# Two products of layer 2 in one VectorE instruction of 2048 columns

### What does this kernel compute?

```python
e = stack([tbl_f[ids[:, f]] for f in range(24)], axis=1)       # [2048, 24, 16]
Xk = X0 = e
for W in (W0, W1, W2):                                          # 64 outputs each
    Wr = W.reshape(24, Xk.shape[1], 64)
    Xk = einsum('bfd,bhd,fho->bod', X0, Xk, Wr)
    outs.append(Xk.sum(axis=2))
h = concatenate(outs + [dense_ctx], axis=1)                     # [2048, 208]
h = relu(h @ W_top1 + b_top1); h = relu(h @ W_top2 + b_top2)
return h @ W_top3
```

### What does the change do?

One instruction now makes two products, for neighbouring blocks h and h + 1 of the same fields. The fields are read twice through a broadcast view, the two blocks and the two buffers lie side by side. The instruction waits for both blocks and both buffers, and its end raises the count of products by two.

```diff
-            def product(q, s):
+            def two_products(q, s):
                 n, h = 3 * q + s // HGS, s % HGS
+                z = (STEPS * q + s) % NZ
                 if STEPS * q + s >= NZ:
-                    dve.wait_ge(contracted, STEPS * q + s + 1 - NZ)
+                    dve.wait_ge(contracted, STEPS * q + s + 2 - NZ)
                 if s < HGS:
                     dve.wait_ge(x1w_in[q % 2][h], loads_of(q))
+                    dve.wait_ge(x1w_in[q % 2][h + 1], loads_of(q))
                 if h == 0:
                     dve.wait_ge(x0w_ready, n + 1)
-                nc.vector.tensor_tensor(prod[:, (STEPS * q + s) % NZ, :], ring[n % 2].rearrange("p k c -> p (k c)"),
-                                        x1w[:, q % 2, h, :], ALU.mult).then_inc(multiplied, 1)
+                fields = ring[n % 2].rearrange("p k c -> p (k c)").unsqueeze(1).broadcast_to([128, 2, COLS])
+                nc.vector.tensor_tensor(prod[:, z:z + 2, :], fields, x1w[:, q % 2, h:h + 2, :], ALU.mult).then_inc(multiplied, 2)
@@ slot
-                for s in range(STEPS):
-                    product(q, s)
+                for s in range(1, STEPS, 2):
+                    two_products(q, s - 1)
```

### Where does the old version spend its time?

The page is one execution under the profiler, slowest core; times in us unless marked ns, Lnnn a source line. Parts: engine busy times, 40 slices in busy tenths (PEclk is TensorE's granted clock), DMA queues, the critical chain, the costliest instruction groups (busy, mean ns, idle before and its releaser), DMA issues.

```text
span 755.7 us, 10896 instructions
## 1 busy us (share of the span) xinstructions
PE 690.2 (91%) x4265; PEld 293.7 (39%) x4265; DVE 494.7 (65%) x468; ACT 380.4 (50%) x726; POOL 364.5 (48%) x388
## 2 busy tenths in 40 slices
PE   1167798989999999999999999999999999999987
PEld 0012243434434443444444444444444344343442
DVE  4007387785888568487888568487888558477930
ACT  1051356565555565456555565446564655545432
POOL 6777777757777472734756472725665000000000
PEclk9997799999999999999999999999999999999999
DMA  6029155655555515455555525355565535245500
GB/s 126 7 54 208 24 132 118 132 130 132 134 133 134 126 35 136 99 129 130 133 131 132 130 58 133 76 128 130 132 131 131 126 81 132 53 113 127 124 1 0
DMA packets 43263, 81.66 MB, mean 108 GB/s; under 512 B 15717, under 2 KB 22509, under 8 KB 43197
## 3 DMA queue, kind: packets, MB, share of 16 engines
q1 hardware_dynamic: 30925, 77.81, 42.9%
q0 software_dynamic: 12288, 3.17, 4.7%
HBM read 72.54 MB, written 8.40 MB: 107 GB/s over the span
## 4 chain that ended last, share of the span: by engine, by line
PE 87%; ACT 3%; POOL 3%; DVE 3%; issue 2%; DMA 2%; SPq 0%; ACTq 0%; DVEq 0%
PE acc L549 44%; PE acc L539 11%; PE misc L572 6%; PE ring L525 5%; PE ring L599 4%; PE ring L532 3%; POOL emb L211 3%; PE misc L581 3%; PE misc L564 2%; DVE prod L441 2%; PE misc L516 2%; PE ring L590 2%; PE ring L591 2%; PE misc L556 2%; DMA x1w<-x_rows 1%
## 5 line engine op out<-in xcount | busy, mean ns | idle before, releaser
L441 DVE TENSOR_TENSOR prod<-ring,x1w 128x1024 f32<-128x1024 f32 x384 | 443.2, 1217 | 170.3 <-PE ring L525 159.9
L211 POOL DMA_INDIRECT emb<-in_table,idx x384 | 364.3, 949 | 216.0 <-issue 114.0
L549 PE MATMUL acc<-prod,w 128*64 128x512 f32 x1536 | 374.5, 606 | 6.7 <-DVE prod L441 4.6
L246 ACT ACTIVATE squares<-ring 120x1024 f32<-120x1024 f32 x96 | 98.2, 1026 | 133.3 <-PE ring L532 132.7
L549 PEld LDWEIGHTS acc<-prod,w 128*64 128x64 f32 x1536 | 96.0, 137 | 174.2 <-issue 132.2
L539 PE MATMUL acc<-squares,w 120*64 120x512 f32 x384 | 103.0, 626 | 1.2 <-ACT squares L246 1.2
L277 ACT ACTIVATE diag<-misc,own_row 128x192 f32<-128x192 f32 x256 | 83.4, 455 | 8.8 <-PE misc L556 8.8
L289 ACT ACTIVATE gram<-misc 128x416 f32<-128x416 f32 x64 | 57.8, 905 | 55.9 <-PE misc L572 54.2
L572 PEld LDWEIGHTS misc<-diag,x2t 128*64 128x64 f32 x1024 | 53.0, 135 | 36.6 <-issue 35.7
L572 PE MATMUL misc<-diag,x2t 128*64 128x104 f32 x1024 | 57.5, 253 | 0.7 <-ACT x2t L269 0.7
L237 ACT ACTIVATE x0p<-misc 48x256 fp32r<-48x256 f32 x128 | 48.5, 379 | 19.1 <-PE misc L516 17.8
(11 more groups left out here) (53 smaller groups left out, 274.9 us busy)
## 6 DMA issues: line engine op xcount, KB each, us to landing
x1w<-x_rows SPq DMA_DIRECT2D x128, 512.0 KB, 6.8
x_rows<-x SPq DMA_DIRECT2D x64, 128.0 KB
emb<-in_table,idx POOLq DMA_INDIRECT x384
wt<-in_wt SPq DMA_DIRECT2D x1, 512.0 KB, 5.7
w<-in_w SPq DMA_DIRECT2D x1, 384.0 KB, 4.1
w<-in_w SPq DMA_DIRECT2D x2, 192.0 KB, 5.1
wt1a<-in_wt SPq DMA_DIRECT2D x1, 256.0 KB, 4.9
idx<-in_ids SPq DMA_DIRECT2D x1, 180.0 KB, 3.3
```

Source lines behind the costliest of these rows:

```text
L211: nc.gpsimd.indirect_dma_start(out=emb[:, t % 2, f, :], out_offset=None, in_=x["tables"][f], in_offset=bass.IndirectOffsetOnAxis(ap=idx[:, ...
L246: nc.scalar.activation(squares[:, c, :], ring[b][0:ONE].rearrange("p k c -> p (k c)"), ACT.Square)\
L441: nc.vector.tensor_tensor(prod[:, (STEPS * q + s) % NZ, :], ring[n % 2].rearrange("p k c -> p (k c)"), x1w[:, q % 2, h, :], ALU.mult).then ...
L549: m = nc.tensor.matmul(acc[q % 2][H * k:H * k + H, :], w1[:, h * FGS + f, :], z[:, k * BLK:(k + 1) * BLK], start=s == 0, stop=s == STEPS - 1)
```

### What were the times without the change?

| what | before |
|---|---|
| time, median of 3 runs (range) | 756.92 us (755.86 to 757.47) |
| profiled execution: its time, its span | 757.78 us, 755.7 us |
| TensorE matmuls busy | 690.2 us (91%) |
| VectorE busy | 494.7 us (65%) |
| TensorE / VectorE busy from 0 to 60 us | 17.79 / 11.56 us |
| TensorE / VectorE busy from 60 to 120 us, granted clock | 52.79 / 41.67 us, 0.83 |
| TensorE / VectorE busy from 360 to 540 us, granted clock | 179.26 / 131.06 us, 1.00 |

### What happened to the run time?

Change in run time: +0.55%.

The changed kernel takes 760.25 us (759.51 to 762.16, six runs) against 756.56 us before (755.86 to 757.47, six runs). The ratio is 1.0055, with an interval of 1.0044 to 1.0065: slower by 4.2 us by the ratio (3.3 to 4.9 us); the medians are 3.7 us apart. The first three of the six runs of before are the ones that gave the 756.92 us of its page. The two profiled executions differ by less, 760.05 against 757.78 us with spans of 758.0 and 755.7 us, because the profiled execution of before was itself later than all six of its timed runs.

What follows compares the result with a forecast made beforehand. The prediction took TensorE to bound most of the kernel. The start's +2.0 us, 0.15 us back each from slots 2, 4 and the first, and 0.5 us for a late slot summed to +2.0 us: 758.9 us, range 756.3 to 761.5 us.

Steps and rivals of the forecast that it cites:

- TensorE bounds the middle and VectorE has room: Middle of the kernel: TensorE busy 179.26 of 180 us; VectorE mostly waits for it, so the pairs' later hand-over mostly fits.
- about 0.3 us of room at the ninth contraction of a middle slot: Tightest place seen: the pair ends near 409.85 us, the ninth contraction starts near 410.2 us, about 0.3 us left.
- A pair lasts about 2.25 us and saves 0.1 to 0.2 us on four products: VectorE: a pair lasts at most 2.31 us, estimated 2.25 us; four products save about 0.1 to 0.2 us.
- The start costs about 2.0 us: First slot: pair waits for two loads; one contraction, 1.1 to 2.0 us, plus 1.0 us later start, less clock: +2.0 us.
- The earlier rise of the clock gives part of it back: Start: TensorE working without a break raises its clock earlier, which offsets part of the loss; no size given.
- Slots 2 and 4 and the first slot give back 0.15 us each: Slots 2 and 4, where TensorE waits for VectorE's split after a product group, and the first slot: 0.15 us back each.
- The way to 756.2 us: Strongest rival: VectorE overlaps more at the start and shorter products pull in every turn and split; no own chance given.
- One late slot costs 0.5 us: One late slot, where the product group starts later than in the middle, may lose 0.5 us.

### Why was the prediction right in direction and short in size?

**What decided the time.** The change made the kernel slower by 4.2 us by the ratio (3.3 to 4.9 us; the medians are 760.25 and 756.56 us), about twice the 2.0 us that were predicted. The cause is that in two places TensorE has no other work while a pair of products is made. In the first of the 32 slots the first two pairs wait for two loads each and hand over both products at their end; in the last two slots only the hand-over is later. With single products in these two places alone, and 178 of 192 pairs kept, the kernel took 755.82 us against 755.75 us for the kernel before on the same chip (ratio 1.0007, 0.9998 to 1.0015).

**TensorE bounds the middle and VectorE has room: right.** The product instructions became 12.3 us shorter in all, and VectorE's idle time before them grew by 13.5 us. TensorE was busy for the same 358.52 us from 180 to 540 us, and for the sums of x1 (VectorE's reduction of layer 1's output, one a slot) of slots 7 to 31 the changed kernel's lag behind the kernel before stood at about 0.6 us in the two traces. The prediction saw about 0.3 us of room at the ninth contraction of a middle slot; there a weight load now waits 0.55 us and the matmuls show no stop.

**A pair lasts about 2.25 us and saves 0.1 to 0.2 us on four products: right.** A pair takes 2285 ns, and two back to back take 4.49 us against 4.62 us for four single products, so each instruction saved is worth 0.13 / 2 = 0.065 us. The Trainium skill, "VectorE: DVE Perf Modes", in the section on the TRN2 errata, gives an fp32 `tensor_tensor` add of N columns a duration of N + 151 cycles at 0.96 GHz, by which an estimate is 1224 ns for 1024 columns and 2291 ns for 2048; the traces of these multiplications agree, with 1217 and 2285 ns. The Trainium skill, "Vector Engine (DVE) Microarchitecture Reference", in the section "Measured stream behaviour on trn2", puts the fixed cost per instruction after overlap at about 75 ns for streams of 32-bit integers; the 65 ns here, of fp32, is a little under it.

**The start costs about 2.0 us: the mechanism was right, and the size as far as it can be told.** The changed kernel with its tail put back to single products, so that the start's pairs remain as a cost, was 2.9 us slower than before (2.0 to 3.9 us); with both ends put back 0.5 us remained (-0.2 to 1.1 us). The start is thus worth about 2.4 us, uncertain by about 1 us. Each half of the mechanism was also put into the kernel before alone. Waiting for the second load cost 1.5 us (0.8 to 2.1 us). Letting contraction 0 wait for product 1 cost 1.0 us (0.0 to 1.9 us), which is not clear of zero. Either moves contraction 0 from 59.03 us to 61.45 or 61.81 us, 1.37 us behind the start of the instruction that the second load released; with the pair it starts at 63.25 us, 2.44 us behind it. Both halves bring the same wait for the second load, so the two costs overlap and need not add up.

**The earlier rise of the clock gives part of it back: not shown.** The prediction named no size for it. TensorE's granted clock, before and then after:

```profile
62.00:66.00 4.00, 4.00 (x12) 0.50 0.54 135
66.00:70.00 4.00, 4.00 (x12) 0.50 0.90 208
70.00:74.00 4.00, 4.00 (x18) 0.88 1.04 243
```

```profile
62.00:66.00 4.00, 2.75 (x8) 0.50 0.57 138
66.00:70.00 4.00, 4.00 (x18) 0.80 0.87 220
70.00:74.00 4.00, 3.96 (x20) 1.00 1.07 241
```

The columns are the stretch in us, its length, TensorE's busy time with its matmuls, the granted clock, the DMA share and GB/s. 0.50 is 1.2 GHz, the lower of the clock's two levels, and 1.00 is 2.4 GHz. In the profiled execution of before the clock was still at 0.50 from 66 to 70 us, after the change it was 0.80 there on the mean. So the two traces, side by side, show less of a loss at the start than the timed runs do. But that the change made the clock rise earlier does not follow: in the same stretch three other profiles, with single products at the start and no wait added there, had 0.67, 0.75 and 0.86, and another with pairs at the start had 0.84. This profile of before is a late one; the one at 0.86, of a kernel that is the same in its first 30 slots, reached the sums of x1 from slot 2 on 2.7 us earlier. What the clock gives back in a timed run stays open.

**Slots 2 and 4 and the first slot give back 0.15 us each: too much.** Between the sums of x1 for slots 2 and 7 the lag fell from 0.82 to 0.64 us, 0.18 us in all, where the prediction had two times 0.15 us for slots 2 and 4. The 0.15 us of the first slot can't be told apart from the loss at the start. The way to 756.2 us that the prediction named, shorter products that pull in every turn and split, did not come: behind slot 7 the lag stays where it is.

**One late slot costs 0.5 us: the tail was mis-sized, and this is the largest miss of a term.** The ninth contraction of slot 30 moved the next spread of fields by 0.55 us (lag 0.74 to 1.29 us), much as predicted for one late slot. What the prediction did not see is that contraction 0 of slot 31, the last, stops as well: the lag rose from there to 2.16 us, and to 2.28 us at the last sum of layer 3 (733.45 against 731.17 us). That is 1.5 us in the trace instead of 0.5 us. The hand-over alone, made in the kernel before by letting even contractions of the last two slots wait for the odd product too, cost 1.2 us (0.5 to 1.9 us) and brought back the stops in both places. In slots 5 to 29 TensorE does layer 1 and pair sums for a later slot between the spread and the first contraction of the next slot, so the pair is ready in time; slots 30 and 31 have no such work left. In slots 5 to 29 this cover was read from the code and from the unbroken rows, and not taken away by an experiment.

The terms as measured, 2.4 us at the start and 1.2 to 1.5 us at the tail less 0.2 us, make 3.4 to 3.7 us, against a predicted sum of 2.0 us, the 4.2 us measured by the ratio and the 3.7 us between the medians. The largest part of the gap that these terms show is the second stop at the tail.

### What carries over to other kernels?

Making two results in one instruction saves one instruction's fixed part (0.065 us here) and delays the first result by nearly a whole product (2285 less 1217 ns, about 1.07 us), so it can pay only where the consumer has other work for that long. Look at the first and the last iterations by themselves: there the work that hides a delay is missing, and 14 of 192 instructions made all of the loss here that could be measured. Keep the merged form for the middle, and single steps where inputs arrive one by one or where the interleaved work runs out; that mix was level with the kernel before (755.82 against 755.75 us) and not faster, as the merged engine was not the bound.

### What was not expected?

The start of the same program differs between executions by about as much as the effects under study: from slot 2 up to slot 30 the profiles of two kernels with the same code were 2.7 us apart, and TensorE's granted clock from 66 to 70 us was 0.50 in one and 0.86 in the other. On one chip alone 23 runs of the kernel before lay between 754.78 and 757.75 us. A single pair of traces showed 2.3 us of a difference whose medians are 3.7 us apart; the timed runs were needed for the size, and the traces for the place.
